# Attention and expert block on eight cores: the front reordered, query heads stored in another layout, stage borders taken out, and output chunks summed in place

## What was changed

- Front: four input tiles in place of two; the norm's constant, the masks and the biases have signals of their own; value ones are set by GpSimd; the key rows with the position columns are loaded after the last tile; key products are spread over the tiles, one bank after each; two query weight heads are fetched at once.
- Query heads lie in DRAM as [head, half, 32, 4 x 1024], so that each half is 32 rows of 8 KB.
- The three barriers become waits on single signals. The router weights are loaded during attention, the shared gate and up weights start once the last output product is added, slot registers are loaded during the shared down product, and the last head's steps go from long to short. The last six roundings of down weights don't wait for those before them.
- Down stage: a chunk's sum is made in place in the tile that its residual was loaded to, in three sets of buffers, and the last three chunks have three sets more. Four row buffers instead of five take the down product's output.

```diff
@@ -89,7 +89,7 @@
     dout = hout.ap()
 
     k_d = dram_own("k_rot", [2, 2, 128, T], BF16)
-    q_d = dram_own("q_rot", [HKV, 2, 128, NQ], BF16)
+    q_d = dram_own("q_rot", [HKV, 2, 32, 4 * NQ], BF16)
     xa_d = dram_own("x_attn", [NQ, E], F32).ap()
     acc_d = dram_own("x_shared", [NQ, E], F32).ap()
     xs_d = dram_own("x_slots", [NSLOT * 128, E], BF16).ap()
...
-    xst = [at((128 + 8 * r) * KB, E, F32) for r in range(2)]
+    xst = [at(8 * r * KB, E, F32) for r in range(4)]
...
@@ -219,7 +221,7 @@
 
     def q_rot_out(n):
         h, cc = n // 2, n % 2
-        return [q_d.ap()[h, ab, :, cc * 512:(cc + 1) * 512] for ab in range(2)]
+        return [bass.AP(q_d, (h * 2 + ab) * 128 * NQ + cc * 512, [[NQ, 4], [4 * NQ, 32], [1, 512]]) for ab in range(2)]
 
     def store_rotated(n):
         SP.wait_ge(r_out.sem, n + 1)
...
     def load_query_head(h):
         for ab in range(2):
-            SP.dma_start(out=q_aug[h % 2][32 * ab:32 * (ab + 1), :].rearrange("p (g t) -> p g t", t=NQ),
-                         in_=bass.AP(q_d, (h * 2 + ab) * 128 * NQ, [[NQ, 32], [32 * NQ, 4], [1, NQ]])
-                         ).then_inc(qh_in[h % 2].sem, 16)
+            SP.dma_start(out=q_aug[h % 2][32 * ab:32 * (ab + 1), :], in_=q_d.ap()[h, ab]).then_inc(qh_in[h % 2].sem, 16)
+
+    def load_key_tables(c):
+        for r, d in enumerate((dkcos, dksin)):
+            SP.dma_start(out=ktab[r], in_=d[c]).then_inc(kt_in.sem, 16)
 
     def front_sync():
         SP.dma_start(out=xst[0], in_=dx[0:128, :]).then_inc(x_in[0].sem, 16)
-        SP.dma_start(out=conb, in_=dconb).then_inc(con_in.sem, 16)
-        SP.dma_start(out=xst[1], in_=dx[128:256, :]).then_inc(x_in[1].sem, 16)
-        SP.dma_start(out=conf, in_=dconf).then_inc(con_in.sem, 16)
+        SP.dma_start(out=conf, in_=dconf).then_inc(eps_in.sem, 16)
+        SP.dma_start(out=conb, in_=dconb).then_inc(id_in.sem, 16)
+        for t in range(1, 4):
+            SP.dma_start(out=xst[t], in_=dx[t * 128:(t + 1) * 128, :]).then_inc(x_in[t].sem, 16)
+        SP.dma_start(out=bv_rows, in_=dbv).then_inc(con_in.sem, 16)
         SP.dma_start(out=bias, in_=dbias).then_inc(con_in.sem, 16)
-        SP.dma_start(out=bv_rows, in_=dbv).then_inc(con_in.sem, 16)
-        for r, d in enumerate((dkcos, dksin)):
-            SP.dma_start(out=ktab[r], in_=d[0]).then_inc(kt_in.sem, 16)
-        for t in range(2, 16):
-            SP.wait_ge(ln_out.sem, t - 1)
-            SP.dma_start(out=xst[t % 2], in_=dx[t * 128:(t + 1) * 128, :]).then_inc(x_in[t % 2].sem, 16)
-            if t == 3:
-                for h in range(HKV):
-                    SP.dma_start(out=k_aug[64:128, h * T:(h + 1) * T], in_=dkaug).then_inc(ka_in.sem, 16)
-            if t >= 7 and t % 4 == 3:
-                c = t // 4 - 1
-                store_rotated(2 * c)
-                store_rotated(2 * c + 1)
-                for r, d in enumerate((dkcos, dksin)):
-                    SP.dma_start(out=ktab[r], in_=d[c + 1]).then_inc(kt_in.sem, 16)
+        load_key_tables(0)
+        for t in range(4, 16):
+            SP.wait_ge(ln_out.sem, t - 3)
+            SP.dma_start(out=xst[t % 4], in_=dx[t * 128:(t + 1) * 128, :]).then_inc(x_in[t % 4].sem, 16)
+            if t >= 9 and t % 2 == 1:
+                n = (t - 9) // 2
+                store_rotated(n)
+                if n % 2 == 1:
+                    load_key_tables(n // 2 + 1)
         SP.wait_ge(ln_out.sem, 16)
+        for h in range(HKV):
+            SP.dma_start(out=k_aug[64:128, h * T:(h + 1) * T], in_=dkaug).then_inc(ka_in.sem, 16)
         SP.wait_ge(t_turn.sem, 32)
         for r, d in enumerate((dqcos, dqsin)):
             SP.dma_start(out=qtab[r], in_=d).then_inc(qt_in.sem, 16)
+        store_rotated(4)
+        store_rotated(5)
+        load_key_tables(3)
...
     def front_gpsimd():
+        POOL.wait_ge(x_in[0].sem, 16)
         for r in range(4):
             POOL.dma_start(out=wv[:, r * 4 * KVD:(r + 1) * 4 * KVD], in_=dWv[r]).then_inc(wv_in[r].sem, 16)
-        POOL.wait_ge(t_turn.sem, 2)
+        POOL.memset(v_one, 1.0).then_inc(v_init.sem, 1)
         for r in range(4):
             POOL.dma_start(out=wk[r], in_=dWk[r]).then_inc(wk_in[r].sem, 16)
+        for h in range(2):
+            POOL.dma_start(out=wq[h], in_=dWq[h]).then_inc(wq_in[h].sem, 16)
         for n in range(NKR + NQR):
-            if n == 6:
-                POOL.wait_ge(ln_out.sem, 16)
-                for h in range(2):
-                    POOL.dma_start(out=wq[h], in_=dWq[h]).then_inc(wq_in[h].sem, 16)
...
+    def add_keys(g):
+
+        c, j, ab = g // 4, g // 2 % 2, g % 2
+        n = 2 * c + j
+        if n >= 2 and ab == 0:
+            PE.wait_ge(r_rd.sem, n - 1)
+        if c == 0:
+            PE.wait_ge(wk_in[2 * j + ab].sem, 16)
+        for f in range(FT):
+            m = PE.matmul(PS(4 + 2 * j + ab), wk[2 * j + ab][:, f * 128:(f + 1) * 128],
+                          xT3[:, f, c * 512:(c + 1) * 512], start=f == 0, stop=f == FT - 1)
+        if ab == 1:
+            m.then_inc(r_mm.sem, 1)
+
     def front_tensor():
-        PE.wait_ge(con_in.sem, 64)
+        PE.wait_ge(id_in.sem, 16)
         for t in range(17):
             if t < 16:
                 PE.wait_ge(ln_out.sem, t + 1)
@@ -328,20 +346,10 @@
                     m = PE.matmul(PS(2 + u % 2), xT3[:, f, u * 128:(u + 1) * 128],
                                   wv[:, f * KVD:(f + 1) * KVD], start=f == 0, stop=f == FT - 1)
                 m.then_inc(v_mm.sem, 1)
-                if u % 4 == 3:
-                    c = u // 4
-                    for j in range(2):
-                        n = 2 * c + j
-                        if n >= 2:
-                            PE.wait_ge(r_rd.sem, n - 1)
-                        for ab in range(2):
-                            if c == 0:
-                                PE.wait_ge(wk_in[2 * j + ab].sem, 16)
-                            for f in range(FT):
-                                m = PE.matmul(PS(4 + 2 * j + ab), wk[2 * j + ab][:, f * 128:(f + 1) * 128],
-                                              xT3[:, f, c * 512:(c + 1) * 512],
-                                              start=f == 0, stop=f == FT - 1)
-                        m.then_inc(r_mm.sem, 1)
+                if u >= 3:
+                    add_keys(u - 3)
+        for g in range(13, 16):
+            add_keys(g)
...
         stats(0)
-        DVE.memset(v_one, 1.0).then_inc(v_init.sem, 1)
-        DVE.wait_ge(v_init.sem, 1)
...
                 if u == 0:
-                    DVE.wait_ge(con_in.sem, 64)
+                    DVE.wait_ge(con_in.sem, 32)
+                    DVE.wait_ge(v_init.sem, 1)
...
-                if u % 4 == 3:
-                    rotate_keys(u // 4, 0)
-                if u % 4 == 0 and u >= 4:
-                    rotate_keys(u // 4 - 1, 1)
-        rotate_keys(3, 1)
+                if u >= 4 and u % 2 == 0:
+                    rotate_keys((u - 4) // 4, (u - 4) // 2 % 2)
+        for j in range(2):
+            rotate_keys(3, j)
...
     def front_scalar():
-        ACT.wait_ge(con_in.sem, 64)
+        ACT.wait_ge(eps_in.sem, 16)
         for t in range(16):
...
-    stage_end()
...
-    steps = [(h, p) for h in range(HKV) for p in range(NP)]
+    steps = [(h, p if h < HKV - 1 else NP - 1 - p) for h in range(HKV) for p in range(NP)]
...
-        if p == 0 and g0 == 0:
+        if b == 2 * pair0[h * NP]:
             PE.wait_ge(qh_in[h % 2].sem, 32 + 48 * (h // 2))
...
     def attention_tensor():
         PE.wait_ge(kh_in.sem, 32 * HKV)
+        PE.wait_ge(v_cp.sem, 16)
+        PE.wait_ge(r_rd.sem, NKR + NQR)
         PE.wait_ge(ka_in.sem, 16 * HKV)
...
     def attention_vector():
+        DVE.wait_ge(r_out.sem, NKR + NQR)
...
     def attention_scalar():
+        for s in range(2):
+            ACT.wait_ge(r_st[s].sem, 32 * (NKR + NQR) // 2)
...
     def attention_gpsimd():
+        POOL.wait_ge(r_mm.sem, NKR + NQR)
         for f in range(FT):
             POOL.dma_start(out=wo[:, f * E:(f + 1) * E], in_=dWo[f]).then_inc(wo_in.sem, 16)
+        POOL.wait_ge(v_cp.sem, 16)
+        POOL.dma_start(out=wr.rearrange("p (a b) -> p a b", b=8),
+                       in_=bass.AP(hWr, 0, [[NEXP, 128], [128 * NEXP, FT], [1, NEXP]])).then_inc(wr_in.sem, 16)
         for k in range(4 * NEXP):
-            if k >= 2:
+            if 2 <= k < 4 * NEXP - FREE_RUN:
                 POOL.wait_ge(dn_cast[k % 2].sem, 16 * (k // 2))
             POOL.dma_start(out=dnb_d[k // NEXP, k % NEXP], in_=dDNe[k // NEXP, k % NEXP]
                            ).then_inc(dn_cast[k % 2].sem, 16)
...
-    stage_end()
...
     def wo_sync():
-        SP.dma_start(out=bo_rows, in_=dbo).then_inc(bo_in.sem, 16)
+        SP.wait_ge(o_mm.sem, NPAIR)
         for t in range(8):
+            if t == 1:
+                SP.wait_ge(o_out.sem, len(steps))
+                SP.dma_start(out=bo_rows, in_=dbo).then_inc(bo_in.sem, 16)
             if t >= 2:
                 SP.wait_ge(wo_add.sem, 2 * (t - 1))
```

(146 more changed lines are left out.)

## The computation

```python
def attention(x, Wq, bq, Wk, bk, Wv, bv, Wo, bo):     # 8 kv heads, 4 query heads each, d = 64
    q, k, v = x @ Wq.T + bq, x @ Wk.T + bk, x @ Wv.T + bv
    q, k = rope(q), rope(k)
    att = softmax(where(causal, q k^T / sqrt(d), -inf))
    return (att @ v) @ Wo.T + bo

def ffn(x, W_g, Wg, Wu, Wd, Ws_gate, Ws_up, Ws_down):  # 8 experts of 1408, top 2, shared 2816
    shared = silu(x @ Ws_gate) * (x @ Ws_up) @ Ws_down
    p, idx = top_k(softmax(x @ W_g), 2)
    routed = sum over the two experts e of p_e * ((silu(x @ Wg[e]) * (x @ Wu[e])) @ Wd[e])
    return routed + shared

x = x + attention(layernorm(x), ...)      # x: (4, 2048, 2048) float32
x = x + ffn(layernorm(x), ...)
```

## The kernel as it stood

| | before |
|---|---|
| median of 3 runs | 2677.32 us (2651.09 to 2793.64) |
| the profiled execution | 2658.52 us |
| its span on the slowest core | 2656.5 us |
| TensorE matmul busy | 2100.2 us (79%) |
| VectorE busy | 859.8 us (32%) |
| ScalarE busy | 653.4 us (25%) |
| GpSimd busy | 288.6 us (11%) |
| moved by DMA | 419.13 MB |

### Profiler output for the unedited kernel

One profiled execution on the slowest core, in us unless ns is written; L12 is line 12 of the kernel. 1 busy time (PEld: TensorE's weight loads), 2 busy tenths in 40 slices (PEclk: granted clock), 3 DMA queues, 4 the chain that ended last, 5 costly groups with the idle time before them and its releaser, 6 DMA issues.

```text
span 2656.5 us, 39341 instructions; the slowest of 8 cores (2625.9 to 2656.5 us)
## 1 busy us (share of the span) xinstructions
PE 2100.2 (79%) x12110; PEld 1126.0 (42%) x12253; DVE 859.8 (32%) x1587; ACT 653.4 (25%) x894; POOL 288.6 (11%) x355
## 2 busy tenths in 40 slices
PE   2678978866866687969999889599989998896771
PEld 1333433322322233534444444377767766542330
DVE  4443368866866672430010111011111111001102
ACT  2330027755755571210000111000000000121110
POOL 0012320000000002211000000000100000013212
PEclk9899979988988898989999899799999999998986
DMA  8327569999999704458446488899999999979896
GB/s 196 122 86 150 111 116 169 132 114 115 115 113 112 102 1 112 143 122 179 76 71 109 133 192 205 148 174 173 173 177 172 173 172 190 311 278 293 289 286 205
DMA packets 94622, 419.13 MB, mean 158 GB/s; under 512 B 13676, under 2 KB 19820, under 8 KB 67436
## 3 DMA queue, kind: packets, MB, share of 16 engines
q0 software_dynamic: 38256, 265.34, 57.4%
q1 hardware_dynamic: 42936, 127.14, 17.5%
q10 hardware_dynamic: 13248, 24.12, 2.4%
HBM read 539.08 MB, written 129.70 MB: 252 GB/s over the span
## 4 chain that ended last, share of the span: by engine, by line
PE 51%; DMA 25%; DVE 7%; issue 6%; another core or an unknown queue 4%; ACT 3%; DVEq 2%; POOL 2%; ACTq 0%; SPq 0%; POOLq 0%; PEldq 0%; PEld 0%
PE psum L1159 15%; DMA arena<-gu_experts 11%; PE psum L1004 10%; PE psum L1018 5%; DMA arena<-rows,arena 5%; PE psum L770 4%; DVE arena L610 4%; PE psum L548 4%; PE psum L353 3%; PE psum L517 3%; PE psum L341 2%; DMA arena<-down_rounded 2%; PE psum L567 2%; ACT arena L649 2%
## 5 line engine op out<-in xcount | busy, mean ns | idle before, releaser
L1159 PE MATMUL psum<-arena 128*128 x5039 | 759.1, 299 | 133.9 <-DMA arena<-down_rounded 61.3
L1159 PEld LDWEIGHTS psum<-arena 128*128 128x128 bf16 x5060 | 497.1, 98 | 380.8 <-issue 175.4
L610 DVE TENSOR_REDUCE arena<-psum 128x1 f32<-128x512 f32 (+1 forms) x576 | 384.2, 690 | 136.4 <-PE psum L521 110.9
L517 PE MATMUL psum<-arena 128*128 128x512 bf16 (+1 forms) x619 | 222.2, 370 | 161.6 <-DMA arena<-q_rot 97.3
L649 ACT ACTIVATE arena<-psum 128x1024 bf16<-128x1024 f32 x288 | 290.2, 1023 | 211.6 <-PE psum L548 209.4
L1004 PE MATMUL psum<-arena 128*128 128x512 bf16 x1379 | 305.9, 382 | 16.2 <-DMA arena<-gu_shared 14.5
L1244 DVE TENSOR_TENSOR arena<-psum,arena 128x256 bf16<-128x256 f32 x132 | 54.5, 413 | 543.2 <-ACT arena L1279 543.2
L1004 PEld LDWEIGHTS psum<-arena 128*128 128x128 bf16 x1408 | 138.4, 98 | 182.8 <-issue 19.5
L1279 ACT ACTIVATE arena<-psum 128x256 bf16<-128x256 f32 x132 | 49.5, 375 | 609.5 <-PE psum L1159 609.5
L548 PE MATMUL psum<-arena 128*128 128x512 bf16 x576 | 185.6, 386 | 16.1 <-ACT arena L649 9.6
L517 PEld LDWEIGHTS psum<-arena 128*128 128x128 bf16 x640 | 63.3, 99 | 312.8 <-issue 285.7
(11 more groups left out here) (116 smaller groups left out, 1544.3 us busy)
## 6 DMA issues: line engine op xcount, KB each, us to landing
arena<-gu_experts POOLq DMA_DIRECT2D x88, 1024.0 KB, 28.6
down_rounded<-dn_experts POOLq DMA_DIRECT2D x32, 1408.0 KB, 26.9
arena<-down_rounded POOLq DMA_DIRECT2D x32, 1408.0 KB, 20.9
arena<-x_tm SPq DMA_DIRECT2D x24, 1024.0 KB, 6.7
rows<-arena ACTq DMA_DIRECT2D x92, 256.0 KB, 7.5
arena<-gu_shared POOLq DMA_DIRECT2D x22, 1024.0 KB, 8.5
x_slots<-zero_rows SPq DMA_DIRECT2D x23, 512.0 KB, 44.6
arena<-x_slots SPq DMA_DIRECT2D x23, 512.0 KB, 4.9
```

The source lines that it names most:

```text
L517: m = PE.matmul(PS(b % 2, k * w, (k + 1) * w), q, k_aug[:, h * T + k0: h * T + k0 + w], start=True, stop=not diag)
L610: DVE.tensor_reduce(out=pm3[:, g0:g0 + ng, k0 // 512], axis=AX.X, op=OP.max, in_=PS(b % 2, 0, ng * w).rearrange("p (g c) -> p g c", c=w)). ...
L1159: return PE.add_instruction(mybir.InstMatmult(start_tensor_calc=start, stop_tensor_calc=stop, tile_size=(128, 128), tile_position=(0, 0), ...
```

## A guess before measuring

The prediction took the kernel, where changed, as bound by TensorE's waits for data, not its own work. Gains of 97 + 65 + 16 + 8 + 5 + 15 + 16 = 222 us, less 15 us, take 2657 to 2450 us, range 2390 to 2525.

## Timing with the edit

New time over old: 0.9389, so faster.

The changed kernel took 2511.14 us, the median of four runs (2495.53 to 2677.41), where the kernel before took 2664.78 us beside it: ratio 0.9389, 95% interval 0.9263 to 0.9514. The median contains two runs that were disturbed on one die; the ratio leaves those out, and the two undisturbed runs took 2495.53 and 2499.64 us. The profiled execution took 2499.64 us, its span is 2498.0 us, against 2656.5 us, so 158.5 us less. 2450 us was forecast, with a range of 2390 to 2525 us.

The account below looks back on a forecast made before the run.

Parts of the forecast that it names:

- 15 us of contention: Output stage: 15 us given back because transfers now meet the rounding of weights.
- heads came late because of when they were asked for: Query heads, rival in the old-layout run: request time caused the waits; under 20 us of wait, about 2500 us; no chance given.
- bytes set their arrival: Heads and input tiles come as late as before; only borders and tail pay, about 2640 us; chance of within 2% 0.04.
- TensorE's waits for the query heads return whole (97 us): Attention: with 32 runs of 8 KB per half, all five waits for query heads, 97.3 us, come back.
- a quarter of the packets and so a quarter of the time: Query head loads: 32 runs of 8 KB instead of 32 x 4 of 2 KB need a quarter of the turns.
- The front returns 65 us, and 5 us at the border: Front: four input buffers, bias split off, key work spread return 65 us; border into attention 5 us, an estimate.
- The border behind attention returns the 16.2 us for the router weights: Stage border behind attention: TensorE's wait for the router weights, 16.2 us, comes back.
- 8 us forecast from the shared weights: Border before the shared product: some 8 of the 14.5 us wait for shared gate and up weights come back.
- Three sets of buffers in the down stage return 15 us of waits for down weights: Down stage: three gather sets return perhaps 15 of 61.3 us of weight waits, as four output rows take some back.
- six sets 16 us of the tail: After the last matmul: six sets shorten the tail from 54 to 38 us, 16 us less.

## Looking back

### Why the prediction was right in its direction, and where it was too large

The forecast was 2450 us, from 2657 us less 222 us of gains plus 15 us of contention; the range of 2390 to 2525 us held the time, 2499.64 us in the profiled execution. **The main cause of the gain is the layout of the query heads.** With only that change in the kernel before, the time fell from 2655.81 to 2567.35 us; with only that taken out of the changed kernel, 104.5 us of TensorE waits for heads came back and the ratio to the kernel before went from 0.9389 to 0.9725. The rivals, that heads came late because of when they were asked for, or that bytes set their arrival, fell: the same heads, asked for in the same place beside the roundings of the down weights, landed after 60, 45 and 30 us in runs of 2, 4 and 8 KB.

- **TensorE's waits for the query heads return whole (97 us): right**, in the waits 97.3 to 0; in time the layout alone brought 88 us, as the wait for the router weights grew from 16.2 to 30.1 us. The reason given, a quarter of the packets and so a quarter of the time, was right only in kind: a head with runs of 8 KB still takes 30 us, half of the 60 us. It was enough since TensorE needs the head about 39 us after the request. The first head, fetched beside the output weights and before a rounding had landed, took 19.6 us in runs of 2 KB and 23.5 us in runs of 8 KB, so the run length isn't what sets the time everywhere. The Trainium skill, "DMA: Bandwidth & Descriptors", section "Queues, rings and completion order", says that each DMA engine goes round the queues it has work for and drains a whole packet of one before it turns to the next. The direction of the three landing times agrees; no run here shows how many runs go in one turn.
- **The front returns 65 us, and 5 us at the border: too large**, 42.5 us on the slowest cores. The term was mis-sized: TensorE's waits for normalized tiles, 82 to 88 us before, are still 35 to 37 us on the six cores at full clock, so they gave back about 50 us and attention began 50 to 60 us sooner there. The other two cores, the slowest among them, had a lower clock besides. Two stretches of the slowest core and one of a core of the other die (length, busy PE, PEld, DVE, ACT, POOL, clock, DMA share, GB/s):

```profile
70.00:120.00 50.00, 50.00 (x252) 23.62 (x251) 29.83 (x54) 17.87 (x26) 7.49 (x6) 0.81 0.54 162
170.00:220.00 50.00, 50.00 (x192) 20.70 (x191) 16.53 (x25) 0.00 (x0) 14.33 (x13) 0.81 0.63 138
70.00:120.00 50.00, 44.93 (x275) 23.05 (x279) 32.63 (x60) 21.38 (x30) 7.49 (x6) 1.00 0.62 178
```

On the slowest core the granted clock stood at 0.81 from 70 to 220 us, steady, neither at the level of 2.4 GHz nor at that of 1.2 GHz. Before that, from 16 to 50 us, it had been 1.00, with TensorE busy for 21.56 of 34 us. The core of the other die began attention at 301.3 us, 18 us sooner. Why two cores of eight had the low clock, no run tells. It cost the kernel little: in an execution with nothing added but a 128-byte transfer after each head, the eight cores had a granted clock of 1.00 from 90 to 140 us and attention began at 304.1 us on the slowest, but the output projection waited 8.6 us for a residual sum and the time was 2495.23 us.
- **The border behind attention returns the 16.2 us for the router weights: right, but a new wait of 15.3 us stands in its place** at the start of attention, which the forecast lacked. Without the barrier 16 output weight transfers are asked for beside the last query stores, which then land 28 us after their issue, and ScalarE waits for them before it writes the first shift rows. With the output weights asked for only once those stores had landed, they landed within 5 us and that wait went.
- **That wait was not worth its 15 us either.** With it gone the ratio to the kernel before was 0.9434, not less than the 0.9389 of the changed kernel: the output projection then waited 24.7 us for the first residual sum. The rounding of the down weights had become the limit. Its last transfer landed at 888 us, against 885 us in the changed kernel, though attention ended 25 us earlier, and the output bias, asked for 25 us earlier, was used at the same moment, 889.8 against 889.7 us. That is read from the two traces; no run shortened the rounding.
- **15 us of contention in the output stage: mis-sized for this trace**, where the slowest core of the changed kernel shows no such wait and the output projection shrank by 10.7 us (8 us forecast from the shared weights). The mechanism is real: it was 9 to 12 us on all eight cores of the execution in which attention began 15 us sooner, 4 to 8 us with the down stage of before put back, and 22 to 26 us with the stores let through first.
- **Three sets of buffers in the down stage return 15 us of waits for down weights, and six sets 16 us of the tail: the step that failed.** The waits for down weights fell by 6.3 us (61.3 to 55.0) and the tail by some 6 us (54.5 to 49.2) on the slowest cores. With the down stage of before put back into the changed kernel, the part up to the last matmul was the same on the slowest core (292.4 against 293.6 us); over the eight cores the stage was 4 us longer by the medians (348.2 against 343.8 us), so all the sets together bring that much of the 31 us. The forecast counted the sets and not who owns a tile: where a sum is made in place, the residual of the chunk three later can be loaded only after the store has landed, 9 us a chunk in the rows. VectorE waited 172.0 us for those loads, which it hadn't before, and GpSimd, which asks for gathers and weights, waited 139.1 us for sums, where it had waited 126.2 us. That this chain is what kept the third set from paying is read from those waits; no run had three sets and sums in tiles of their own.

By stages, 42.5 + 95.9 + 10.7 + 9.4 = 158.5 us, where 70, 113, 8 less 15, and 31 us were forecast, 207 us in all. Three terms were too large, by 28, 17 and 22 us. That the time still lay in the range owes something to luck: the 15 us held back for contention weren't needed in this trace and made up for a part of it.

### What to carry to other kernels

A transfer on the critical path that shares its engines with large background transfers can be paid for by its number of runs: here the bytes stayed the same and the landing time halved from runs of 2 KB to runs of 8 KB. Lay it out so that the reader's runs are long, even where the writer's stay short, and measure beside the real background, as beside other transfers the length made no such difference. Before the gains of several waits are added up, look for background work whose end doesn't move (here the rounding of weights) and take the sum only as far as that. A third buffer brought little where load, sum and store all use the same tile; count which wait each tile's reuse needs.

### What the runs showed of the hardware

- The same 512 KB from DRAM to SBUF, beside two rounding transfers of 1,408 KB each (DMA share 1.00), took 30, 45 and 60 us in runs of 8, 4 and 2 KB. Each of the two halvings of the run added 15 us; neither doubled the time. Beside the output weights, before a rounding had landed, the same transfer took 23.5, 25.6 and 19.6 us, so the length had no such effect there.
- The roundings keep their pace whatever TensorE does: the 26th of 32 was asked for 451.4 us after the first in the kernel before (821.4 less 370.0) and 450.7 us after it in the changed one (781.5 less 330.8), though attention had lost its waits. From the third on, which is asked for some 140 us after the first two, each is asked for when the one two before has landed, every 13 to 14 us on the mean (10 to 16).
- In one execution of the changed kernel two cores of one die had a granted clock of 0.81, steady from 70 to 220 us, while the other six had 0.99 or 1.00 at the same work; with the old layout put back, two cores had 0.81 there and again from 360 to 460 us. Four other runs of the changed front had 1.00 on all eight cores from 90 to 140 us.
- In the kernel before, TensorE stood idle for 19.6 us at one head, up to 575.6 us. Its granted clock was 0.50 from 560 to 575 us, the lower level of 1.2 GHz, and 1.00 again from 580 us on.
- Setting 128 x 16384 bf16 ones takes GpSimd 13.82 us, as long as VectorE (13.71 us), so moving it there cost nothing but GpSimd's time.
